# New order of issue on every engine, with the exponentials' table loaded right after the last gelu

**Profile.** One profiled execution on the slowest core, in us unless ns is written; L12 is line 12 of the kernel. 1 busy time (PEld: TensorE's weight loads), 2 busy tenths in 40 slices (PEclk: granted clock), 3 DMA queues, 4 the chain that ended last, 5 costly groups with the idle time before them and its releaser, 6 DMA issues.

```text
span 154.6 us, 2797 instructions; the slowest of 8 cores (151.3 to 154.6 us)
## 1 busy us (share of the span) xinstructions
PE 137.1 (89%) x809; PEld 99.6 (64%) x809; DVE 113.4 (73%) x393; ACT 100.5 (65%) x211; POOL 76.0 (49%) x85
## 2 busy tenths in 40 slices
PE   0482999999999999989995899987999999999991
PEld 0441659698788888848574576753576677668770
DVE  6001827699597978789997998798989969728561
ACT  3136603539999998659399789797985966741310
POOL 5044565572985845323141675454694474194300
PEclk9999999999999999999999999999999999999999
DMA  4989999966875401883866894685040074001023
GB/s 43 211 202 262 159 315 344 323 237 155 211 280 142 170 0 33 239 240 81 233 71 160 247 211 98 111 189 158 0 93 0 0 38 130 0 0 68 2 92 115
DMA packets 21554, 21.88 MB, mean 142 GB/s; under 512 B 11680, under 2 KB 14051, under 8 KB 21539
## 3 DMA queue, kind: packets, MB, share of 16 engines
q1 hardware_dynamic: 21539, 21.70, 56.1%
HBM read 18.11 MB, written 1.06 MB: 124 GB/s over the span
## 4 chain that ended last, share of the span: by engine, by line
PE 52%; DMA 13%; DVE 12%; ACT 11%; SPq 5%; issue 4%; POOL 1%; DVEq 0%; ACTq 0%; POOLq 0%
PE X L1826 6%; DMA wd<-whole 6%; DMA wslot<-in_w 4%; PE YA L315 4%; PE X L1681 3%; DMA late<-in_wd 3%; PE YA L316 3%; PE YA L317 3%; PE G L1788 3%; PE U L1788 3%; ACT wgu L718 3%; PE HB L1741 3%; PE X L1560 2%; DVE down_am L1064 2%; PE YB L315 2%
## 5 line engine op out<-in xcount | busy, mean ns | idle before, releaser
L524 POOL TENSOR_TENSOR w_both<-wslot,w_both 128x648 fp32r<-128x648 f32 (+1 forms) x12 | 19.1, 1603 | 15.3 <-ACT w_both L704 15.3
L575 POOL TENSOR_TENSOR late<-gu 128x344 f32<-128x344 f32 x16 | 14.7, 921 | 13.8 <-ACT gu L817 10.1
L560 POOL TENSOR_TENSOR x<-x,bias 128x512 f32<-128x512 f32 x12 | 15.4, 1292 | 3.9 <-PE X L1681 3.9
L1788 PE MATMUL G<-wgu,q_t 128*128 128x344 bf16 x64 | 12.0, 309 | 2.2 <-DVE gu L1301 2.2
L1788 PE MATMUL U<-wgu,q_t 128*128 128x344 bf16 x64 | 11.9, 309 | 0.4 <-DVE gu L1314 0.4
L704 ACT ACTIVATE w_both<-wslot 128x648 fp32r<-128x648 f32 (+1 forms) x12 | 8.7, 741 | 4.0 <-DMA wslot<-in_w 2.2
L315 PE MATMUL YA<-w_both,c_hi 128*128 128x512 f32 x24 | 11.2, 465 | 0.0
L315 PE MATMUL YB<-w_both,c_hi 128*128 128x512 f32 x24 | 11.1, 462 | 0.0
L1826 PE MATMUL X<-wd,q_t 128*128 128x512 bf16 (+1 forms) x44 | 10.8, 380 | 0.0
L751 ACT ACTIVATE c_hi<-X 128x512 fp32r<-128x512 f32 x8 | 4.8, 598 | 9.3 <-PE X L1681 7.8
L817 ACT ACTIVATE gu<-gu,s 128x344 f32<-128x344 f32 x16 | 9.2, 577 | 2.2 <-DVE gu L1301 2.2
(11 more groups left out here) (258 smaller groups left out, 410.1 us busy)
## 6 DMA issues: line engine op xcount, KB each, us to landing
wslot<-in_w SPq DMA_DIRECT2D x8, 324.0 KB, 6.7
late<-in_wgu SPq DMA_DIRECT2D x10, 256.0 KB, 7.7
wgu_s<-scales SPq DMA_DIRECT2D x4, 344.0 KB, 8.7
wslot<-in_w SPq DMA_DIRECT2D x4, 328.0 KB, 4.1
wgu_s<-in_wgu SPq DMA_DIRECT2D x5, 256.0 KB, 9.2
x<-in_x SPq DMA_DIRECT2D x4, 256.0 KB, 7.6
bias<-in_bias SPq DMA_DIRECT2D x3, 256.0 KB, 4.3
wslot<-in_b SPq DMA_DIRECT2D x3, 256.0 KB, 7.5
```

The lines of the kernel that those rows point to most:

```text
L524: g.tensor_tensor(lo, wslot[n % WSLOTS][:, 0:w], hi.bitcast(fp32), ALU.subtract).then_inc(w_lo_ok, 1)
L560: g.tensor_tensor(x[:, t, :], x[:, t, :], bias[l][:, :], ALU.add).then_inc(xb_ok[l], 1)
L575: g.tensor_tensor(hh[t % 2][:, c * ICH:(c + 1) * ICH], gu[:, c % 2, 1, :], gu[:, c % 2, 0, :], ALU.mult).then_inc(h_ok, 1)
L1788: last = mm(bank[b][:, 0:ICH], q_t[t % 2][:, k, :], wgu[:, k, at:at + ICH], start=(k == 0), stop=(k == KH - 1))
```

**Old kernel.**

| | us |
|---|---|
| time, median of 3 (lowest, highest) | 155.87 (155.34, 157.05) |
| profiled execution, its time | 156.32 |
| its span on the slowest core (the 8 cores: 151.3 to 154.6) | 154.6 |
| TensorE busy, matmul | 137.1 (89%) |
| VectorE busy | 113.4 (73%) |
| ScalarE busy | 100.5 (65%) |
| GpSimd busy | 76.0 (49%) |

**Computes.**

```python
h = gelu(embedding @ W0 + b0)
h = gelu(h @ W1 + b1)
att = softmax(h @ W2 + b2)                         # 8 shares for each sample
agg_w = einsum('bk,koi->boi', att, weight)
out = einsum('boi,bih->boh', agg_w, x) + (att @ bias_k)[:, :, None]
...
x = x + L0_ffn(L0_cond(x, cond, ...), ...)         # softmax router, top 2 of 8 experts
x = x + L1_ffn(L1_cond(x, cond, ...), ...)         # grouped convolution of 9 taps, top 2 of 8
x = x + L2_ffn(L2_cond(x, cond, ...), ...)         # rms norm; integers; silu(gate) * up; down
x = x + L3_ffn(L3_cond(x, cond, ...), ...)         # router of 15, mapped to 8 experts
```

**Modification.** No instruction computes anything else. The lists of the five engines are put in another order, the explicit activation that brings in the exponentials' table (`warm_exp`) moves, and the fillers on TensorE go from 13 to 10 in other places. Here is the start of each list; the diff goes on in the same manner to nearly the end of each.

```diff
             load_networks(1)
             load_piece(0)
+            load_group(0)
             load_small()
+            load_piece(1)
+            load_group(1)
             load_kernels(0)
+            load_piece(2)
+            load_piece(3)
             load_x(0)
-            load_piece(1)
-            load_piece(2)
-            load_group(0)
-            load_piece(3)
-            load_bias0()
-            load_group(1)
             load_x(1)
...
             split_low(0)
             split_low(1)
             mixed_bias(0)
+            scale_weights_rest(0)
             split_low(2)
             split_low(3)
             diagonal(1)
-            mixed_bias(1)
-            scale_weights_rest(0)
+            diagonal(2)
+            scale_weights_rest(1)
...
             warm_gelu()
             networks_first_out(0)
             networks_second_out(0)
+            split_high(0)
             networks_first_out(1)
-            split_high(0)
             networks_second_out(1)
+            warm_exp()
+            attention_exps(0)
             split_high(1)
-            attention_exps(0)
+            mixed_bias_high(0)
             attention_exps(1)
-            mixed_bias_high(0)
             split_high(2)
             split_high(3)
...
             channel_mask()
+            largest_weights(0)
             attention_less_largest(0)
             attention_shares(0)
-            attention_less_largest(1)
+            weight_scales(0)
             keep_attention(0)
-            largest_weights(0)
+            largest_weights(1)
             first_diagonal(0)
             first_diagonal(1)
+            attention_less_largest(1)
+            mixed_bias_low(0)
             attention_shares(1)
-            mixed_bias_low(0)
...
-            warm_up(2)
+            warm_up(1)
             attention_logits(0, free=(net_act[1], 0, 4))
-            warm_up(2)
+            warm_up(3)
+            turn_attention(0, free=None)
+            warm_up(1)
+            repeat_attention(0, free=(att_dve[0], 0, 5))
+            warm_up(1)
             attention_logits(1, free=(att_dve[0], 0, 2))
-            turn_attention(0, free=None)
-            warm_up(2)
-            repeat_attention(0, free=(att_dve[0], 0, 5))
-            warm_up(2)
             mix_first(0, free=None)
             mix_first(1, free=None)
-            warm_up(3)
+            warm_up(2)
             turn_attention(1, free=(diag0_ok, 0, 2))
             warm_up(2)
             cond_turned(0, 0, free=(att_dve[1], 0, 3))
             repeat_attention(1, free=(att_dve[1], 0, 7))
-            context(free=(bd_ok, 0, 2))
+            turn_weights(0, 0)
+            turn_weights(0, 1)
+            turn_weights(1, 0)
             hidden_logits(0, 0, free=(rep_ok, 0, 2))
```

More of the change, by code:

```diff
@@ L456, in _ @@
             load_bias1()
+            load_piece(12)
             load_rmsw()
             load_group(11)
-            load_piece(12)
+            load_piece(11)
             load_group(12)
-            load_piece(11)
+            load_piece(13)
             gate_up_scales_out()
@@ L475, in _ @@
             turn_down(13, 2)
+            turn_down(14, 2)
+            turn_down(14, 1)
+            load_piece(14)
+            down_scales_out()
             turn_down(14, 0)
-            load_piece(13)
-            turn_down(14, 1)
-            turn_down(14, 2)
             turn_products(0)
-            down_scales_out()
-            load_piece(14)
             down_scales_in()
+            load_piece(15)
+            load_bias3()
             turn_products(1)
             turn_products(2)
-            load_bias3()
             store(0)
@@ L608, in _ @@
             scale_weights_rest(7)
+            split_low(10)
+            add_bias(0, 2)
             scale_weights_rest(8)
             scale_weights_rest(9)
-            split_low(10)
             add_bias(1, 0)
-            add_bias(0, 3)
+            add_bias(1, 1)
             scale_weights_rest(10)
             scale_weights_rest(11)
-            add_bias(1, 1)
             root_mean_square(0)
             scale_weights_rest(12)
-            split_low(11)
+            add_bias(0, 3)
+            add_bias(1, 2)
+            add_bias(1, 3)
             root_mean_square(1)
@@ L622, in _ @@
             gated(1, 0)
-            add_bias(1, 2)
+            split_low(11)
+            scale_weights_rest(13)
             gated(2, 0)
-            scale_weights_rest(13)
             gated(3, 0)
@@ L646, in _ @@
             gated(1, 3)
+            split_low(15)
             gated(2, 3)
@@ L843, in _ @@
             networks_second_out(0)
+            split_high(0)
             networks_first_out(1)
-            split_high(0)
             networks_second_out(1)
+            warm_exp()
+            attention_exps(0)
             split_high(1)
-            attention_exps(0)
+            mixed_bias_high(0)
             attention_exps(1)
-            mixed_bias_high(0)
             split_high(2)
             split_high(3)
+            scale_weights(0)
+            scale_weights(1)
             input_high(0, 0)
             logits_low(0, 0)
-            scale_weights(0)
+            scale_weights(2)
             exps(0, 0)
-            scale_weights(1)
-            context_out()
+            keep_weights(0, 0)
             split_high(4)
+            keep_weights(0, 1)
             hidden_high(0, 0)
             input_high(0, 1)
+            keep_weights(1, 0)
+            keep_weights(1, 1)
             logits_low(0, 1)
+            scale_weights(3)
             phases(0)
-            keep_weights(0, 0)
             exps(0, 1)
[L866 to L869, removed]
+            phases_high(0)
             split_high(5)
-            keep_weights(1, 1)
+            split_high(6)
             keep_weights(2, 0)
-            warm_exp()
-            phases_high(0)
-            scale_weights(3)
+            keep_weights(2, 1)
+            keep_weights(3, 0)
             scale_weights(4)
             input_high(0, 2)
-            split_high(6)
+            context_out()
+            hidden_high(0, 1)
+            keep_weights(3, 1)
+            scale_weights(5)
             split_high(7)
@@ L881, in _ @@
             logits_low(0, 2)
-            keep_weights(2, 1)
             phases(1)
-            keep_weights(3, 0)
-            scale_weights(5)
+            input_high(1, 0)
             exps(0, 2)
-            keep_weights(3, 1)
+            split_high(8)
             phases_high(1)
-            split_high(8)
+            keep_weights(4, 0)
+            split_high(9)
+            hidden_high(0, 2)
+            keep_weights(4, 1)
             scale_weights(6)
[L891 to L895, removed]
+            split_high(10)
+            mixed_bias_high(1)
+            keep_weights(5, 0)
             convolved(1)
-            keep_weights(5, 0)
             keep_weights(5, 1)
+            scale_weights(7)
+            scale_weights(8)
+            logits_low(1, 0)
             keep_weights(6, 0)
-            scale_weights(7)
-            logits_low(1, 0)
             keep_weights(6, 1)
-            scale_weights(8)
-            scale_weights(9)
             exps(1, 0)
-            split_high(10)
             keep_weights(7, 0)
             keep_weights(7, 1)
+            input_high(1, 1)
             hidden_high(1, 0)
-            input_high(1, 1)
+            scale_weights(9)
             keep_weights(8, 0)
@@ L914, in _ @@
             logits_low(1, 1)
-            mixed_bias_high(1)
+            exps(1, 1)
             input_high(0, 3)
-            exps(1, 1)
+            scale_weights(10)
             phases(2)
-            scale_weights(10)
             logits_low(0, 3)
             keep_weights(9, 1)
+            keep_weights(10, 0)
             exps(0, 3)
-            keep_weights(10, 0)
+            phases_high(2)
+            hidden_high(1, 1)
             keep_weights(10, 1)
-            hidden_high(1, 1)
-            phases_high(2)
             scale_weights(11)
@@ L934, in _ @@
             input_high(1, 2)
-            split_high(11)
+            scale_weights(12)
+            whole_weights(12, 0)
             quantised_input(0)
             logits_low(1, 2)
-            scale_weights(12)
+            split_high(11)
+            split_high(12)
             phases(3)
-            whole_weights(12, 0)
+            whole_weights(12, 1)
+            squares(1)
+            whole_weights(12, 2)
+            phases_high(3)
             exps(1, 2)
-            squares(1)
-            phases_high(3)
-            whole_weights(12, 1)
             silu(0, 0)
-            whole_weights(12, 2)
-            split_high(12)
+            scale_weights(13)
             silu(1, 0)
-            scale_weights(13)
+            quantised_input(1)
+            convolved(3)
             silu(2, 0)
-            convolved(3)
             silu(3, 0)
-            quantised_input(1)
+            hidden_high(1, 2)
             whole_weights(13, 0)
```

(108 more changed lines are left out.)

183 lines of the change are left out of this document (84 added, 99 removed).

**Effect.** Change in run time: +3.1%.

| | before | after |
|---|---|---|
| time, median (lowest, highest) | 156.09 us (155.34, 157.05) | 161.16 us (159.84, 161.72) |
| ratio to before, 95% interval | | 1.0309 (1.0221 to 1.0397) |
| profiled execution: its time, its span | 156.32, 154.6 | 161.72, 160.0 |
| spans of the 8 cores in it | 151.3 to 154.6 | 154.7 to 160.0 |
| mean span of the cores over the timed executions | 152.8 | 156.7 |

What follows compares the result with a forecast made beforehand. The first softmax was taken to set the pace at the start, with TensorE full from 31 to 52 us keeping the lead. Sum: 155.87 - 2.3 + 0.5 = 154.1 us, range 151.8 to 156.6.

Steps and rivals of the forecast that it cites:

- Step 1: At the start, on ScalarE: the first softmax's exponential starts at about 12.2 us instead of 14.49, 2.3 us earlier.
- Step 2: Behind the first softmax: later loads (mixing kernels, first tile) should still come in front of their users; no size given.
- Step 3: From 31 to 52 us: TensorE is busy all 21.00 us with the same products reordered, so the start's lead is kept.
- Step 4: From 78 to 105 us: TensorE is busy 24.00 of 27.00 us, block 2's weights come last; 0.5 us given back.
- The strongest other side: New in-order lists stall on late producers: 2.3 us gain lost at start, 1.5 us more idle at 78-105; 157.4 us.

**Why the prediction was wrong.**

Forecast were 154.1 us (151.8 to 156.6), with a chance of 0.14 for slower by over 1%. Measured were 161.16 us against 156.09, a ratio of 1.0309 (1.0221 to 1.0397). In what follows, "mean span" is the mean over the cores of all timed executions, readings at a granted clock under 0.995 left out: 152.8 us before, 156.7 after.

**The main cause.** The new order makes TensorE wait for two things in the second half of the kernel, and with both taken away 3.7 of the 3.9 us of mean span come back. The first is that small operations of VectorE are now issued while GpSimd is in a long operation, and stand until it ends: a 128x1 product took 1.32 us instead of 0.16 and ended at 113.32, with GpSimd's subtraction (113.31). TensorE waited 0.97 us behind it and 0.86 us behind another held one at 147 us, on every core. With GpSimd's late operations cut to 16 columns the second wait was gone on all cores, the first on seven of eight, and the mean span fell by 2.0 us; the same cut in the kernel before gave nothing (152.9 against 152.7). The second is the in-order DMA queue: the turn of the first product is issued behind a weight piece, the scales and one more weight turn, at 101.1 to 104.8 us instead of 98.1 to 101.5, and TensorE waited 0.16 to 2.0 us for it. With only the queue put in the order in which things are ready the mean span fell by 1.5 us. With both it was 153.0 us, against 152.8 before (153.5 against 156.8 after when no reading is left out, so 3.3 us). Each single effect carries about 1 us of uncertainty. On the slowest core, which is the metric, both together left 2.0 us over the kernel before (158.6 against 156.6), and that rest isn't settled.

**Step 1: the exponential starts 2.3 us earlier, near 12.2 us. Right in mechanism, too large in size.** On core 1, from which the forecast was read, it started at 12.62 instead of 14.49, 1.87 us earlier (median of the cores 11.7 against 13.7, 2.0 us), and VectorE's logits were ready at 12.05, where 12.0 was forecast. The term had kept the last gelu at its old place; it came 0.99 us later, because the first weight piece's copy was put ahead of it and waited 1.73 us for its DMA. The table load itself took 1.28 us as before, and ended behind the logits. The Trainium skill ("ScalarE: Activation LUTs", What ACT_TABLE_LOAD costs) adds a drain of about 1.38 us to each switch of tables; here the next activation starts at 12.51, where the load ends (11.21 plus 1.28), so this trace doesn't show one.

**Step 2: later loads come in front of their users. Held at the start.** The first tile's mixing began 1.6 us earlier (median of the cores, 20.0 against 21.6), with the mixing kernels and the tile in place.

**Step 3: a lead gained at the start is kept between 31 and 52 us, since TensorE was busy for all 21.00 us there. Wrong.** It was busy for 19.10 us after, and a lead of 1.6 us at 20 was none at 57 (57.6 against 57.2, with the same products made). A full engine says that nothing waited in the old order; it does not say that the new order will be as dense. The trace has two held operations of VectorE there, and the two idle times of TensorE that follow them, on core 1:

```profile
38.88 1.81 DVE L1075 TENSOR_SCALAR wscale<-wam 128x2 f32<-128x2 f32 x1
...
46.22 1.78 DVE L1174 SCALAR_TENSOR_TENSOR hw<-keep,rinv,hidden 128x128 f32<-128x128 f32 x1
...
41.82 0.47 PE L315 MATMUL YA<-b_hi,hwt_hi 128*128 128x512 f32 x1 [1.18 <-DVE hwt_lo L1242]
...
48.05 0.33 PE L1764 MATMUL HB<-ident,hw 128*128 128x128 f32 x1 [0.72 <-DVE hw L1174]
```

The two operations take 0.16 and about 0.35 us elsewhere in the same trace, so they are some 1.6 and 1.4 us longer here, each beside a subtraction of GpSimd. In the kernel before the same lines took 0.15 to 0.17 and 0.35 us in this stretch on core 1. The product at 41.82 waits for an operation (`hwt_lo`) that stands behind the first of them in VectorE's list. The two waits, 1.18 and 0.71 us on the mean of the cores, are all of TensorE's 1.9 us of idle time between 31 and 52 us, where before it had 0.07. They are still there in the kernel with the queue in order and GpSimd's late work cut, which touched nothing before 78 us. That the holds cost the lead is read from the trace; no run took these two away.

**Step 4: 0.5 us is given back between 78 and 105 us. The place was near, the size and the mechanism were missed.** At 93 us, with the same products made, the kernel after was 0.4 us behind (93.5 against 93.1). Most of the loss lies right behind that: it was 3.1 us behind at 115 (114.9 against 111.8), past the late turn of the products and the first held product, and 4.3 us at the last product. The term priced idle time of TensorE only up to 105, and knew nothing of holds. Some of the idle time inside its window stays open: between the second and the third mixing of block 2 TensorE idled 2.6 us against 1.7, mostly for VectorE's scales of weights, and no run was made for it.

**The strongest other side: in-order lists stall where a producer comes later than the list supposes, 157.4 us. Right in kind, too small.** That was half of the cause, the DMA queue. It took 2.3 us as lost at the start, where 1.6 us was in fact won, and 1.5 us as lost late, which happens to be what the queue cost. The other half, the holds, was in no rival, though they were in the profile of the kernel before as well: on a core VectorE's operations had 1.3 to 2.7 us in excess of their usual lengths there, and 9.2 to 10.2 us after.

**The headline of the change was harmless.** With only the table load and the first exponential moved in the kernel before, the exponential came 1.8 us earlier (median of the cores), the first tile's mixing 0.4 us, and the mean span was 152.4 against 152.8, within the uncertainty. The damage was in the lists.

**What to carry to other kernels.**

When a change reorders lists on several engines, compare the total busy time of each engine with its number of instructions: VectorE went from 113.4 to 121.8 us with the same 393 instructions, and those 8.4 us were the sign. Compare two orders at steps where both have done the same work, since a step that merely moved in its list looks like a lead or a loss. Look for operations that take several times their usual length and end where GpSimd's does, then check whether a step of TensorE hangs on them. In an in-order DMA queue put what is ready first in front, and move one item at a time with an eye on the next reader: putting the products ahead of the scales only swapped a wait for the products (0.16 to 2.0 us on the cores) for one of up to 3.76 us behind the scales.

**What the runs showed of the hardware that was not expected.**

Small operations were held as long as large ones. A 128x128 product of VectorE took 1.34 us beside GpSimd's addition, although the two began within 0.08 us of each other. VectorE, GpSimd and TensorE on core 1, after:

```profile
147.36 1.34 DVE L1174 SCALAR_TENSOR_TENSOR hw<-top,rinv,hidden 128x128 f32<-128x128 f32 x1
...
147.28 1.27 POOL L560 TENSOR_TENSOR x<-x,bias 128x512 f32<-128x512 f32 x1 [1.80 <-PE X L1681]
...
148.75 0.33 PE L1764 MATMUL HB<-ident,hw 128*128 128x128 f32 x1 [0.85 <-DVE hw L1174]
```

TensorE waited 0.85 us for it. In the kernel before, a product that began 0.04 us ahead of GpSimd's subtraction took its usual 0.16 us, so an order of a few hundredths of a microsecond decides over 1.2 us. Nor is it only products of two tensors: a 128x2 operation with one tensor and constants (TENSOR_SCALAR) took 1.81 us instead of 0.16 beside two operations of GpSimd in a row.

What the loss of one operation is worth depends on what stands behind it: with the DMA queue in order of readiness, one more kernel moved a step of VectorE so that this hold of about 1.1 us was gone, and the mean span rose by 1.0 us (156.2 against 155.2), as TensorE then waited 1.2 us for an addition of GpSimd.

In the kernel whose queue had the products' turn ahead of the scales, TensorE idled 3.76 us on one core. In the 4 us that followed its granted clock was 0.58 on average, and a pair of 128x512 products took 1.91 us where 1.05 us is usual. The four groups of products there took 4.93 us together, where the same groups take some 3.05 us at the full clock, so on this core the wait was paid once more by half. That kernel's undisturbed executions are at 1.041 of the kernel before (1.0296 to 1.0524), against 1.0309 (1.0221 to 1.0397) with the change; the intervals overlap.
